# An eight-block transformer kernel: self-attention's projections ahead, norms chunk by chunk, a difference on TensorE

## The chip, the cores and the metric

The kernel runs on the 8 cores of one Trainium2 chip. Four cores share a batch entry of 1024 tokens; each core answers for 256 tokens of the output. The cores do not speak to each other: what needs all 1024 tokens (the first layer) is computed by every core for itself. The metric is the device time in microseconds of the slowest core. Before the change it is 626.89 us, the median of 3 runs (626.42 to 628.12).

## The reference, cut to what matters

Eight residual blocks in a row on x of 2 x 1024 x 256, in float32. The change touches the first two and the last.

```python
# block 1: a decoder layer on tgt = layernorm(x); its self-attention is masked to the diagonal
sa = v @ sa_out_w.T + sa_out_b          # the softmax over one key is 1
x = _ln(tgt + sa, ln1_g, ln1_b)
ca = cross_attention(x, memory)          # 8 heads, 77 keys
x = _ln(x + ca @ mha_out_w.T + mha_out_b, ln2_g, ln2_b)
ff = relu(x @ lin1_w.T + lin1_b) @ lin2_w.T + lin2_b
x = _ln(x + ff, ln3_g, ln3_b)
# block 2: layernorm, self-attention with 32 heads of 8 features over 1024 keys, then experts by position
q, k, v = (xn @ w for w in (wq, wk, wv))
o = softmax(q @ k.T / sqrt(8)) @ v @ wo + x
# blocks 3 to 7: cross-attention and mixtures of 8 experts, untouched
# block 8 (last): GELU as straight lines between 33 points, everything rounded to 1/256
h = float2fix(x @ w1 + b1, 8)
y = jnp.interp(h, _PWL_X, _PWL_Y)        # steps of 1/4 between -4 and 4
out = float2fix(float2fix(y, 8) @ w2 + b2, 8)
```

## The kernel before, in words

Activations lie with features on the partitions, as two halves of 128 (KD = 2) by tokens. The program has five regions, run one after the other: a (block 1 and the two norms of block 2, all 1024 tokens), s (self-attention and the experts by position), b, c, d (blocks 3 to 8). In a region every part hands each engine its instructions in the order of a list of parts, and engines meet only by semaphores. So the order written is the order run on each engine, and a region ends for all engines when the last is done. All DMAs are issued from SyncE, in order.

Region a works in four chunks of 256 tokens. `layer_norm` takes means by a matmul with a matrix of 1/256 (L243), VectorE subtracts (L286), ScalarE squares (L304), TensorE averages again (L253), ScalarE takes logarithm and exponential for the inverse root (L310, L315), VectorE scales (L291) and applies the gain to the upper features (L294), ScalarE to the lower (L319). A norm with a projection in front does it first (L234), and VectorE adds bias and residual (L275). Each of these steps runs over all four chunks before the next one starts. The diagonal self-attention needs one product of two weights, formed on TensorE (L344, L348) and taken out of PSUM by ScalarE (L354, L357) after the first norm. `cross_attention` computes keys and values of the context (L494 to L503), then all queries (L518), then a pipeline of score, turn and value steps for 8 units of 128 queries. Between parts stand eight `hold_clock` matmuls (L172), whose results nobody reads.

Region s: float32 values are split into a high part that TensorE takes at its quicker format and a low rest. `self_attention` projects half the keys, half the queries, the other half of each (L1424, L1432), picks the rows of the first head group by a matmul, and sends the split queries and keys to DRAM and back for the other seven groups, in two trips (groups 1 to 3 and 4 to 7), so that they come to lie 32 rows apart. A unit is one matmul of 512 keys (L1408) and one maximum on VectorE (L1600); 16 units make a group. The first 20 units and a transposition of the maxima stand ahead of the first score step; values (L1457) are projected between them. Then 64 steps follow: scores (L1498), exponential on ScalarE (L1551), values times probabilities (L1484), two units further on. A projection out (`linear`, L394) and the experts by position end the region.

Region d ends with `fixed_point_network`: 8 hidden blocks in 4 units of 512 columns. VectorE rounds, finds the quarter below, ScalarE evaluates GELU at it and at the next one, VectorE takes the difference (L1124), multiplies by the position (L1127), adds (L1131), rounds (L1136); TensorE projects out (L1084) unit by unit.

## Time and profile before

| | |
|---|---|
| median of 3 runs | 626.89 us |
| profiled execution, whole / span of its slowest core | 624.33 us / 621.5 us |
| spans of the 8 cores | 619.1 to 621.5 us |
| busy: TensorE, VectorE, ScalarE, GpSimd | 94%, 63%, 54%, 26% |
| mean granted TensorE clock of the slowest core | 0.988 |
| region a / s / b to d | to 162.6 / to 305 / to 621.5 us |

The durations all come from the one profiled execution; its span begins with the first instruction and ends with the last. A matmul of float32 stands as two records, so a count of 32 records is 16 matmuls. Records of matmuls overlap, so the length of a merged row divided by its count is the time that one costs in a stream; the longer single durations contain the way through the array. The clock is given as a share of 2.4 GHz: 1.00 is the upper level, 0.50 the lower (1.2 GHz), and values between are stretches with some of each.

### The profile page before, as it was taken

The numbers are of one execution on the slowest core, as the hardware profiler recorded it, in microseconds if no ns is written. First come the engines' busy times: TensorE is split into PE (matmuls) and PEld (weight loads), VectorE is DVE, ScalarE is ACT, GpSimd is POOL, SyncE is SP. The second block draws the span as 40 slices with busy tenths as digits, with TensorE's granted clock in tenths as the row PEclk, the third lists the DMA queues.
The fourth block names the chain that finished last, engine by engine and source line by source line (L and its number), as shares of the span: only waits on it lengthen the run. The fifth ranks groups of instructions, "written<-read, shape, count | busy, mean of one in ns | idle before, by whom it ended". The sixth has DMA issues, their size and how long they took to land. (4 is left out here: it accounts for less than half of the span.)

```text
span 621.5 us, 12067 instructions; the slowest of 8 cores (619.1 to 621.5 us)
## 1 busy us (share of the span) xinstructions
PE 584.0 (94%) x4692; PEld 479.8 (77%) x4692; DVE 393.0 (63%) x816; ACT 334.8 (54%) x644; POOL 162.8 (26%) x143
## 2 busy tenths in 40 slices
PE   7999899999799999998989999999899999999887
PEld 6776689997456444446868999999678999997686
DVE  3347561777678999941274567677647577766657
ACT  4075545324525777785355756662367676744560
POOL 0200006000200000000001879990006699840000
PEclk9799999999899999998999999999999999999999
DMA  8850000400277200000594396654200885400000
GB/s 224 244 163 2 2 1 3 134 2 1 72 200 248 68 1 2 1 2 1 163 309 86 111 296 206 211 196 137 85 2 2 276 269 200 137 1 2 1 1 17
DMA packets 43837, 63.37 MB, mean 102 GB/s; under 512 B 7715, under 2 KB 36230, under 8 KB 43462
## 3 DMA queue, kind: packets, MB, share of 16 engines
q1 hardware_dynamic: 43782, 62.62, 33.3%
q8 instruction: 37, 0.61, 0.4%
q14 instruction: 18, 0.15, 0.1%
HBM read 58.87 MB, written 5.05 MB: 103 GB/s over the span
## 5 line engine op out<-in xcount | busy, mean ns | idle before, releaser
L916 POOL TENSOR_TENSOR f_w1l<-raw,f_w1h 128x512 fp32r<-128x512 f32 x56 | 70.6, 1294 | 84.5 <-ACT f_w1h L880 84.4
L1600 DVE TENSOR_REDUCE self_mp<-ps 128x1 f32<-128x512 f32 x128 | 81.2, 685 | 5.5 <-PE ps L1408 3.0
L1551 ACT ACTIVATE self_pr<-ps 128x1024 f32<-128x1024 f32 x64 | 65.3, 1024 | 26.3 <-PE ps L1498 26.3
L963 DVE CAST f_hh<-ps 128x256 fp32r<-128x256 f32 x112 | 47.3, 422 | 48.1 <-ACT ps L901 47.2
L922 POOL TENSOR_TENSOR f_w2l<-raw,f_w2h 128x512 fp32r<-128x512 f32 x56 | 72.1, 1319 | 2.9 <-ACT f_w2h L884 2.9
L798 PE MATMUL ps<-f_hh,f_w2h 128*128 128x256 f32 x224 | 63.8, 285 | 2.2 <-DVE f_hl L965 2.2
L901 ACT ACTIVATE ps<-ps,vec_sb 128x256 f32<-128x256 f32 x80 | 35.7, 448 | 54.2 <-PE ps L800 54.1
L798 PE MATMUL ps<-f_xh,f_w1h 128*128 128x256 f32 x224 | 64.4, 287 | 0.1
L799 PE MATMUL ps<-f_hl,f_w2h 128*128 128x256 f32 x224 | 63.4, 283 | 0.0
L800 PE MATMUL ps<-f_hh,f_w2l 128*128 128x256 f32 x224 | 63.4, 283 | 0.0
L799 PE MATMUL ps<-f_xl,f_w1h 128*128 128x256 f32 x224 | 63.4, 283 | 0.0
L800 PE MATMUL ps<-f_xh,f_w1l 128*128 128x256 f32 x224 | 63.3, 283 | 0.0
L965 DVE TENSOR_TENSOR f_hl<-ps,f_hh 128x256 fp32r<-128x256 f32 x112 | 47.5, 424 | 3.8
L798 PEld LDWEIGHTS ps<-f_hh,f_w2h 128*128 128x128 f32 x224 | 43.0, 192 | 3.0 <-DVE f_hl L965 3.0
L798 PEld LDWEIGHTS ps<-f_xh,f_w1h 128*128 128x128 f32 x224 | 43.0, 192 | 0.7 <-DVE f_xl L933 0.5
L799 PEld LDWEIGHTS ps<-f_xl,f_w1h 128*128 128x128 f32 x224 | 43.0, 192 | 0.1
L799 PEld LDWEIGHTS ps<-f_hl,f_w2h 128*128 128x128 f32 x224 | 43.0, 192 | 0.0
L800 PEld LDWEIGHTS ps<-f_hh,f_w2l 128*128 128x128 f32 x224 | 43.0, 192 | 0.0
L800 PEld LDWEIGHTS ps<-f_xh,f_w1l 128*128 128x128 f32 x224 | 43.0, 192 | 0.0
L1484 PE MATMUL ps<-self_pr,self_vg 128*16 128x256 f32 x512 | 39.8, 384 | 1.2 <-ACT self_pr L1551 0.6
L1498 PEld LDWEIGHTS ps<-self_qm,self_kk 32*128 32x128 f32 x256 | 18.9, 183 | 26.3 <-issue 22.1
L1408 PE MATMUL ps<-self_kk,self_qg 32*128 32x512 f32 x128 | 39.1, 453 | 0.1
(341 smaller groups left out, 1272.6 us busy)
## 6 DMA issues: line engine op xcount, KB each, us to landing
raw<-in_f_w SPq DMA_DIRECT2D x38, 1024.0 KB, 10.3
raw<-in_fa_w SPq DMA_DIRECT2D x2, 1024.0 KB, 9.1
self_kk<-self_keys SPq DMA_DIRECT2D x1, 2048.0 KB, 11.3
bias_table<-bias_by_offset SPq DMA_DIRECT2D x2, 616.0 KB, 7.6
x_all<-in_xT SPq DMA_DIRECT2D x2, 512.0 KB, 5.9
square_a_sb<-in_square_a SPq DMA_DIRECT2D x1, 1024.0 KB, 12.0
square_slots<-in_square_s SPq DMA_DIRECT2D x1, 1024.0 KB, 15.5
self_keys<-in_keys_pad SPq DMA_DIRECT2D x1, 1024.0 KB, 15.3
```

The costliest lines, as they stand in the source:

```text
L798: pe.matmul(out, st_h, mv_h, start=first, stop=False)
L799: pe.matmul(out, st_h, mv_l, start=False, stop=False)
L800: return pe.matmul(out, st_l, mv_h, start=False, stop=last)
L901: act.activation(full, full, func, bias=bias).then_inc(h_raw, 1)
L916: pool.tensor_tensor(piece1(w1l[:, s], q), piece1(raw1(e), q), piece1(w1h[:, s], q).bitcast(F32), ALU.subtract).then_inc(w1_split, 1)
L922: pool.tensor_tensor(piece2(w2l[:, s], q), piece2(raw2(e), q), piece2(w2h[:, s], q).bitcast(F32), ALU.subtract).then_inc(w2_split, 1)
L963: dve.tensor_copy(hh[:, f % RING, :], full).then_inc(h_high, 1)
L965: dve.tensor_tensor(hl[:, f % RING, :], full, hh[:, f % RING, :].bitcast(F32), ALU.subtract).then_inc(h_split, 1)
L1408: mm = pe.matmul(to, qg[of_head(j), g, i * P:(i + 1) * P], kk[of_head(j), g, half * BANK:(half + 1) * BANK], start=True, stop=True)
L1484: mm = pe.matmul(m.ps[ROWS * j:ROWS * j + COLS, 4, 0:TB], vg[:, kc, g * HG + j, :], pr[:, step // 2 % 2, kc % 2, j, :], start=kc == 0, sto ...
L1551: act.activation(pr[:, step // 2 % 2, :, heads[0]:heads[0] + 2, :].rearrange("p k h q -> p h k q"), m.ps[:, 2 * (step % 2):2 * (step % 2) ...
L1600: dve.tensor_reduce(mp[:, g % 2, i, j, half:half + 1], source, AX, ALU.max).then_inc(misc_free, 1)
```

## The change

Line numbers below with L and a row of an engine are those of the program they stand in, before or after.

- Queue: the vectors and the two weights of the diagonal attention are sent ahead of the second half of x; the product of the weights stands between the first two and the last two means of the first norm, and VectorE takes it out.
- Norms with a projection over four chunks go chunk by chunk: projection of chunk s, mean of s - 1, variance of s - 2, and the like on the other engines.
- Cross-attention of region a: queries 0 and 1, keys and values of the context, scores 0, queries 2, scores 1, queries 3. Holds before the sixth turn and at the end.
- The queries and half the keys of self-attention are projected at the end of region a, into banks 4 to 7, from which the next region takes them. The cast of the picks is done by ScalarE in region a. The value chunks are projected in pairs per bank, the first four ahead of the units, the rest and the other keys between units. Three trips through DRAM; the weights of region b are asked for after the trips.
- Holds at the end of self-attention.
- Fixed-point network: difference as two matmuls into one bank (minus identity times low, identity times high), VectorE multiplies out of PSUM; holds in other places.

```diff
@@ layer_norm @@
     def tensor(pe):
         if linear_of:
...
+            if width == TA:
+                for step in range(len(chunks) + 2):
+                    if step < len(chunks):
+                        project(pe, w, step)
+                    if 1 <= step <= len(chunks):
+                        mean_of(pe, step - 1)
+                    if step >= 2:
+                        variance_of(pe, step - 2)
+                return
...
     def vector(dve):
+        if linear_of and width == TA:
+            for step in range(len(chunks) + 3):
+                if step < len(chunks):
+                    prepare(dve, step)
+                if 1 <= step <= len(chunks):
+                    centre(dve, step - 1)
+                if step >= 3:
+                    scale(dve, step - 3)
+                    gain_high(dve, step - 3)
+            return
...
     def scalar(act):
+        if linear_of and width == TA:
+            for step in range(len(chunks) + 2):
+                if step < len(chunks):
+                    square_of(act, step)
+                if 1 <= step <= len(chunks):
+                    act.wait_ge(var, step)
+                    act.activation(rs[:, step - 1, :], m.ps[:, step - 1, 0:CW], ACT.Ln, bias=m.eps[:, 0:1]).then_inc(log, 1)
+                    act.wait_ge(log, step)
+                    act.activation(rs[:, step - 1, :], rs[:, step - 1, :], ACT.Exp, scale=-0.5).then_inc(rstd, 1)
+                if step >= 2:
+                    gain_low(act, step - 2)
+            return
@@ cross_attention @@
+        queries_of(0)
         if width == TA:
+            queries_of(1)
+            banks_free(pe)
+            keys_of_context(pe)
+            values_of_context(pe)
+            pe.wait_ge(diag, KD)
+            pe.wait_ge(kv_evac, KD + share)
+            for n in range(2):
+                pe.wait_ge(q_evac, KD)
+                scores_of(n)
+                queries_of(n + 2)
             pe.wait_ge(q_evac, NCW * KD)
...
+            if n == NU and width == TA:
+                pe.wait_ge(s_sub, NU - 1)
+                hold_clock(pe, m, 4, 0)
...
+        if width == TA:
+            hold_clock(pe, m, 7, 0)
@@ fixed_point_network @@
-        hold_clock(pe, m, 6, 7)
+
+        def difference(u):
+            if u >= 2:
+                pe.wait_ge(prod, u - 1)
+            pe.wait_ge(g_low, u + 1)
+            pe.matmul(m.ps[:, 6 + u % 2, :], negative[:, :], low[:, u], start=True, stop=False)
+            pe.wait_ge(g_high, u + 1)
+            pe.matmul(m.ps[:, 6 + u % 2, :], m.ident[:, :], high[:, u], start=False, stop=True).then_inc(diff, 1)
+
+        pe.wait_ge(negated, 1)
+        difference(0)
+        hold_clock(pe, m, 5, 7)
+        difference(1)
+        pe.wait_ge(h_evac, NF)
         for u in range(NU):
-            if u >= 1:
-                hold_clock(pe, m, 6 if u < NU - 1 else 2, 7)
+            hold_clock(pe, m, 3, 3, TB)
             pe.wait_ge(hidden, u + 1)
...
+            if u + 2 < NU:
+                difference(u + 2)
...
         def to_product(u):
-            dve.wait_ge(g_low, u + 1)
-            dve.wait_ge(g_high, u + 1)
-            dve.tensor_tensor(high[:, u], high[:, u], low[:, u], ALU.subtract).then_inc(diff, 1)
             dve.wait_ge(rest, u + 1)
             dve.wait_ge(diff, u + 1)
-            dve.tensor_tensor(high[:, u], value[:, u], high[:, u], ALU.mult).then_inc(prod, 1)
+            dve.tensor_tensor(high[:, u], value[:, u], m.ps[:, 6 + u % 2, :], ALU.mult).then_inc(prod, 1)
@@ project_ahead (new), self_attention @@
+    def tensor(pe):
+        wk, wq = (m.weight(pe, "s", f"w{w}") for w in "kq")
+        src_ready(pe, TB)
+        for j in range(KD):
+            for k in range(KD):
+                mm = pe.matmul(m.ps[:, QUERIES_AHEAD + j, 0:TB], wq[:, k, j * P:(j + 1) * P], src[:, k, 0:TB], start=k == 0, stop=k == KD - 1)
+            mm.then_inc(projected, 1)
+        for half in range(2):
+            src_ready(pe, (half + 1) * BANK)
...
+        pe.wait_ge(projected, KD + 2)
...
-    TRIPS = [(1, 4), (4, 8)]
+    TRIPS = [(1, 2), (2, 4), (4, 8)]
...
         send(0)
+        send(1)
+        fetch_queries(0)
         fetch_keys(0)
-        fetch_queries(0)
+        fetch_queries(1)
         fetch_keys(1)
-        send(1)
-        fetch_queries(1)
+        send(2)
+        fetch_queries(2)
         fetch_keys(2)
...
-        keys_of(0)
-        queries_of(0)
-        pe.wait_ge(vector_set, 1)
+        values_of(0)
+        values_of(1)
         pick_first()
-        queries_of(1)
-        keys_of(1)
+        values_of(2)
+        values_of(3)
...
         values(STEPS - 1)
+        hold_clock(pe, m, 3, 3)
         for job in misc_steps[-1]:
             do(job)
+        hold_clock(pe, m, 3, 3)
...
         mm.then_inc(t_full, 1)
+        hold_clock(pe, m, 5, 3)
@@ region a @@
-            r.run([first, exponentials_table(), Part(sync=load_rest), n0, there, sv, n1,
-                   smalls_there, xa, n2, Part(gpsimd=shift_x), held, fa, n3, held, n4, held])
+            ahead = project_ahead(r, m, u, n4.ready)
+            r.run([first, exponentials_table(), Part(sync=load_rest), n0, vectors, n1,
+                   there, smalls_there, xa, n2, Part(gpsimd=shift_x), held, fa, Part(scalar=cast_picks), n3, held, n4, ahead])
```

TensorE at the second projected norm, between the end of cross-attention and the first expert; before:

```order
L234 MATMUL ps<-n_all,square_a_sb 128x256 x16
L243 MATMUL ps<-n_all,mean_w 128x256 x8
L253 MATMUL ps<-sq_a,mean_w 128x256 x8
L172 MATMUL ps<-ones,mean_w 128x128 x8
L820 MATMUL ps<-n_all,raw_0 128x256 x6
```

The same place now (L231 projection, L238 mean, L244 variance):

```order
L172 MATMUL ps<-ones,mean_w 128x128 x7
L231 MATMUL ps<-n_all,square_a_sb 128x256 x8
L238 MATMUL ps<-n_all,mean_w 128x256 x2
L231 MATMUL ps<-n_all,square_a_sb 128x256 x4
L238 MATMUL ps<-n_all,mean_w 128x256 x2
L244 MATMUL ps<-sq_a,mean_w 128x256 x2
L231 MATMUL ps<-n_all,square_a_sb 128x256 x4
L238 MATMUL ps<-n_all,mean_w 128x256 x2
L244 MATMUL ps<-sq_a,mean_w 128x256 x2
L238 MATMUL ps<-n_all,mean_w 128x256 x2
L244 MATMUL ps<-sq_a,mean_w 128x256 x4
L172 MATMUL ps<-ones,mean_w 128x128 x8
```

The work is the same; means and variances moved in between the projections, and the eight holds still stand behind all of it.

TensorE at the head of region s, from the region's first instruction to the first units; before:

```order
L1424 MATMUL ps<-u,square_slots 128x512 x4
L1432 MATMUL ps<-u,square_slots 128x256 x2
L1441 MATMUL ps<-self_kh,self_picks 128x512
L1442 MATMUL ps<-self_kl,self_picks 128x512
L1441 MATMUL ps<-self_kh,self_picks 128x512
L1442 MATMUL ps<-self_kl,self_picks 128x512
L1444 MATMUL ps<-self_qh,self_picks 128x256
L1445 MATMUL ps<-self_ql,self_picks 128x256
L1432 MATMUL ps<-u,square_slots 128x256 x2
L1424 MATMUL ps<-u,square_slots 128x512 x4
L1408 MATMUL ps<-self_kk,self_qg 128x512 x2
L1457 MATMUL ps<-square_slots,u 128x256 x2
```

Now, from two rows ahead of the region's border (L1366 queries, L1371 keys), then values (L1567), picks and units (L1526):

```order
L1366 MATMUL ps<-u,square_slots 128x256 x4
L1371 MATMUL ps<-u,square_slots 128x512 x4
L106 UNCONDITIONAL_BRANCH
L121 UNCONDITIONAL_BRANCH
L1567 MATMUL ps<-square_slots,u 128x256 x4
L1552 MATMUL ps<-self_kh,picks_sb 128x512
L1553 MATMUL ps<-self_kl,picks_sb 128x512
L1552 MATMUL ps<-self_kh,picks_sb 128x512
L1553 MATMUL ps<-self_kl,picks_sb 128x512
L1555 MATMUL ps<-self_qh,picks_sb 128x256
L1556 MATMUL ps<-self_ql,picks_sb 128x256
L1567 MATMUL ps<-square_slots,u 128x256 x4
```

All queries and the first keys have left the region; four value chunks came ahead of the first unit, the other keys went behind it.

TensorE at the end of the fixed-point network, behind the hidden matmuls; before:

```order
L1073 MATMUL ps<-n,raw_2 128x256 x16
L172 MATMUL ps<-ones,mean_w 128x128 x6
L1084 MATMUL ps<-f_h,raw_2 128x256 x4
L172 MATMUL ps<-ones,mean_w 128x128 x6
L1084 MATMUL ps<-f_h,raw_2 128x256 x4
```

Now, to the second output group (L1156 and L1158 differences, L1171 output):

```order
L1156 MATMUL ps<-f_low,f_negative 128x512
L1158 MATMUL ps<-f_high,ident_sb 128x512
L172 MATMUL ps<-ones,mean_w 128x128 x5
L1156 MATMUL ps<-f_low,f_negative 128x512
L1158 MATMUL ps<-f_high,ident_sb 128x512
L172 MATMUL ps<-ones,mean_w 128x128 x3
L1171 MATMUL ps<-f_h,raw_2 128x256 x4
L1156 MATMUL ps<-f_low,f_negative 128x512
L1158 MATMUL ps<-f_high,ident_sb 128x512
L172 MATMUL ps<-ones,mean_w 128x128 x3
L1171 MATMUL ps<-f_h,raw_2 128x256 x4
```

Each of the four differences is two matmuls of 512 columns, and two of them stand between output groups.

## Rows read from the trace of the kernel before

**Rows 1.** The page of the slowest core: span, and busy time of TensorE.

```profile
span 621.5 us, 12067 instructions; the slowest of 8 cores (619.1 to 621.5 us)
PE 584.0 (94%) x4692; PEld 479.8 (77%) x4692; DVE 393.0 (63%) x816; ACT 334.8 (54%) x644; POOL 162.8 (26%) x143
```

**Rows 2.** Engine windows: stretch, length, busy us of five engines, PEclk, DMA share, GB/s.

```profile
16.70:20.70 4.00, 4.00 (x12) 3.09 (x12) 0.00 (x0) 0.80 (x3) 3.63 (x2) 0.50 0.97 288
...
163.00:166.80 3.80, 3.73 (x5) 1.63 (x6) 3.75 (x2) 0.05 (x1) 3.74 (x2) 0.55 0.59 129
...
192.70:262.00 69.30, 69.24 (x697) 32.31 (x696) 65.81 (x125) 50.34 (x54) 0.00 (x0) 1.00 0.13 40
...
285.50:287.00 1.50, 1.41 (x8) 1.44 (x9) 0.29 (x1) 1.25 (x1) 0.00 (x0) 0.69 0.00 0
...
592.00:596.50 4.50, 3.92 (x34) 3.62 (x32) 1.97 (x6) 2.62 (x7) 0.00 (x0) 1.00 0.00 0
```

**Rows 3.** Instructions in order: start, duration, engine, line, operation, idle before. Start.

```profile
8.88 1.99 PE L243 MATMUL ps<-x_all,mean_w 128*128 128x256 f32 x8 [1.29 <-DMA x_all<-in_xT]
...
15.98 1.45 PE L344 MATMUL ps<-vec_sb,square_v_sb 128*128 128x1 f32 x8 [1.65 <-issue]
...
21.52 8.00 PE L234 MATMUL ps<-n_all,t 128*128 128x256 f32 x32 [0.47 <-ACT t L357]
...
49.43 1.30 PE L532 MATMUL ps<-xa_k_diag,xa_qT 128*128 128x308 f32 x4 [0.69 <-DVE xa_sc L665]
```

**Rows 4.** In order of time, second projected norm up to the first expert.

```profile
76.02 7.14 PE L234 MATMUL ps<-n_all,square_a_sb 128*128 128x256 f32 x32 [1.49 <-DVE n_all L680]
...
84.86 0.63 ACT L304 ACTIVATE sq_a<-n_all 128x512 f32<-128x512 f32 x1 [9.44 <-DVE n_all L286]
...
88.76 0.41 ACT L315 ACTIVATE rs_a<-rs_a 128x256 f32<-128x256 f32 x1
...
89.91 1.95 PE L172 MATMUL ps<-ones,mean_w 128*128 128x128 f32 x16
...
91.74 2.86 PE L820 MATMUL ps<-n_all,raw 128*128 128x256 f32 x12
```

**Rows 5.** In order of time, into the self-attention block.

```profile
158.92 2.14 ACT L319 ACTIVATE u<-u,vec_sb 128x256 f32<-128x256 f32 x4
...
161.90 0.69 DVE L299 TENSOR_TENSOR n_all<-n_all,n_own_rs 128x512 f32<-128x512 f32 x1 [0.83 <-ACT n_own_rs L323]
...
162.88 3.52 POOL L1561 MEMSET self_vg<- 128x4096 f32 x1 [58.74 <-POOLq L106]
...
162.91 3.75 DVE L1566 CAST self_picks<-picks_sb 32x512 fp32r<-32x512 f32 x1 [0.32 <-PEq L106]
...
171.71 3.60 PE L1424 MATMUL ps<-u,square_slots 128*128 128x512 f32 x8
...
175.23 0.50 PE L1408 MATMUL ps<-self_kk,self_qg 32*128 32x512 f32 x2
...
176.58 2.47 DVE L1600 TENSOR_REDUCE self_mp<-ps 128x1 f32<-128x512 f32 x4
...
192.68 0.50 PE L1498 MATMUL ps<-self_qm,self_kk 32*128 32x256 f32 x4
```

**Rows 6.** In order of time, the projection out of self-attention.

```profile
285.59 3.33 PE L394 MATMUL ps<-t,square_slots 128*128 128x128 f32 x16 [0.78 <-ACT t L1558]
```

**Rows 7.** In order of time, the fixed-point network.

```profile
603.55 1.50 PE L172 MATMUL ps<-ones,mean_w 128*128 128x128 f32 x12
...
604.03 0.68 DVE L1124 TENSOR_TENSOR f_high<-f_high,f_low 128x512 f32<-128x512 f32 x1
...
604.82 0.69 DVE L1127 TENSOR_TENSOR f_high<-f_value,f_high 128x512 f32<-128x512 f32 x1
...
616.38 1.99 PE L1084 MATMUL ps<-f_h,raw 128*128 128x256 f32 x8
```

**Rows 8.** DMA issues: out<-in, engine, operation, count, KB each, us to landing.

```profile
self_qg<-self_queries SPq DMA_DIRECT2D x1, 384.0 KB, 7.8
```

More of the change, by code:

```diff
@@ L175, in layer_norm @@
 def layer_norm(r, m, name, src, dst, width, src_ready, gain=None, shift=None, linear_of=None, plus=None, plus_ready=always, plus_gain=None,
-               meanwhile=None, behind=None, then=None, prepared=False, again=None):
+               meanwhile=None, behind=None, between=None, then=None, prepared=False, again=None):
     CW = chunk_of(width)
@@ L222, in there, with project @@
             src_ready(eng, (c + 1) * CW)
+    def project(pe, w, c):
+        operand, operand_ready, _, _ = linear_of
+        operand_ready(pe, (c + 1) * CW)
+        if c >= 2:
+            pe.wait_ge(ready, per * (c - 1))
+        for j in range(KD):
+            for k in range(KD):
+                mm = pe.matmul(m.ps[:, 4 + KD * (c % 2) + j, 0:CW], w[:, k, j * P:(j + 1) * P], operand[:, k, at(c)],
+                               start=k == 0, stop=k == KD - 1)
+        mm.then_inc(projected, 1)
@@ L224, in tensor, with mean_of, variance_of @@
+    def mean_of(pe, c):
+        there(pe, c)
+        for k in range(KD):
+            mm = pe.matmul(m.ps[:, c, 0:CW], m.mean_w[:, :], src[:, k, at(c)], start=k == 0, stop=k == KD - 1)
+        mm.then_inc(mean, 1)
+    def variance_of(pe, c):
+        pe.wait_ge(squared, c + 1)
+        for k in range(KD):
+            mm = pe.matmul(m.ps[:, c, 0:CW], m.mean_w[:, :], sq[:, c, k, :], start=k == 0, stop=k == KD - 1)
+        mm.then_inc(var, 1)
     def tensor(pe):
         if linear_of:
-            operand, operand_ready, weight, _ = linear_of
+            _, _, weight, _ = linear_of
@@ L227, in tensor @@
             w = weight.get(pe) if isinstance(weight, Part) else m.weight(pe, *weight)
-            for c in chunks:
-                operand_ready(pe, (c + 1) * CW)
-                if c >= 2:
-                    pe.wait_ge(ready, per * (c - 1))
-                for j in range(KD):
-                    for k in range(KD):
-                        mm = pe.matmul(m.ps[:, 4 + KD * (c % 2) + j, 0:CW], w[:, k, j * P:(j + 1) * P], operand[:, k, at(c)],
-                                       start=k == 0, stop=k == KD - 1)
-                mm.then_inc(projected, 1)
@@ L240, in tensor @@
+            hold_clock(pe, m, 3, 3)
         for c in chunks:
-            there(pe, c)
-            for k in range(KD):
-                mm = pe.matmul(m.ps[:, c, 0:CW], m.mean_w[:, :], src[:, k, at(c)], start=k == 0, stop=k == KD - 1)
-            mm.then_inc(mean, 1)
+            mean_of(pe, c)
+            if between and c == 1:
+                between.tensor(pe)
         if meanwhile:
@@ L250, in tensor @@
         for c in chunks:
-            pe.wait_ge(squared, c + 1)
-            for k in range(KD):
-                mm = pe.matmul(m.ps[:, c, 0:CW], m.mean_w[:, :], sq[:, c, k, :], start=k == 0, stop=k == KD - 1)
-            mm.then_inc(var, 1)
+            variance_of(pe, c)
         if behind:
@@ L362, in get @@
         return w
-    part.tensor, part.scalar, part.get = tensor, scalar, get
+    part.tensor, part.vector, part.get = tensor, vector, get
     return part
@@ L500, in values_of_context, with queries_of @@
         for k in range(KD):
[L501 removed]
+            mm = pe.matmul(m.ps[0:S2, VALUE_BANK, 0:D], ctxT[:, k, :], wv[:, k, :], start=k == 0, stop=k == KD - 1 and bv is None)
         if bv:
[L503 removed]
+            mm = pe.matmul(m.ps[0:S2, VALUE_BANK, 0:D], m.ones[0:1, 0:S2], small[bv][:, :], start=False, stop=True)
         mm.then_inc(kv_full, 1)
     def tensor(pe):
[L507 to L509 removed]
         wq = m.weight(pe, name[1], "wq")
[L512 removed]
+        def queries_of(c):
             src_ready(pe, (c + 1) * CW)
```

263 lines of the change are left out of this document (150 added, 113 removed).

## The prediction

> **What bounds the kernel now.** I read the page's busy shares first, then the engine windows stage by stage, then the instructions in order of time at every place that the diff touches. TensorE is busy 94% of the 621.5 us span [rows 1], so outside a few gaps an edit pays only if it takes matmul time away, lets matmuls start earlier, or makes them run at the full clock. The reader should see four places. At the start the granted clock is at its lower level (0.50, 1.2 GHz) from 16.7 to 20.7 us [rows 2], while the product of two weights is formed; the first projection (16 matmuls of 256 columns, 32 records) then takes 8.00 us [rows 3] where the same 16 take 7.14 us later [rows 4]. At the head of the self-attention block the clock is again low (0.55) [rows 2], nothing is projected yet, and 29.8 us pass from the block's first instruction at 162.9 to the first score matmul at 192.68 [rows 5]. Between 192.7 and 262 VectorE is busy 65.81 of 69.30 us [rows 2] with its maxima, one per unit, four of them in 2.47 us [rows 5] and 128 in all: it sets the pace there and nothing in that loop is edited. At the end the fixed-point network is paced by VectorE: its operations stand end to end, TensorE waits for it and fills the gaps with idle matmuls [rows 7].
>
> **Start, first projected norm, cross-attention.** The weight product moves between the first two means of the first norm. Its weights go ahead of the second half of x in the queue, so I let them land at 9.3, a little after the second half does now (8.88) [rows 3]. Its small matmuls took 1.3 us; the four big ones fill most of the 4.0 us stretch at the low clock [rows 2]. TensorE idles before it (7.2 to 9.3) as it did before the fall at 15.98, so I charge the low clock again: product done 14.3, the last two means 16.1, variances 19.6, and the first projection starts when chunk 0 is scaled, about 20.1 instead of 21.52, this time warm, which gives back 8.00 − 7.14 = 0.9 more. That is 2.3 us ahead. It is spent inside the stage. Projection, mean and variance cost TensorE 16 × 0.43 + 8 × 0.43 + 8 × 0.43 = 13.8 us in either order. What grows is the end of the chunk loop: ScalarE's in-order list now puts the gain of chunk 0 and the logarithm and exponential of chunk 1 (0.54, and about 0.4 each) before the square of chunk 3 (0.63) [rows 4, 5], so the last variance waits some 1.1 us. Then queries 0 and 1, keys and values run (6.1 us), and scores 0 must wait until ScalarE has evacuated keys, values and the first queries (about 1.6 us), since it takes them in that order. ScalarE also evacuates all four chunks of queries before its first exponential, so the two score sets done early buy nothing there. I get scores 2 at 50.2 against 49.43 [rows 3], half of it made up by the exponentials that are ready for two units at once: scores 4, and with it the steady part (3.1 us a unit, TensorE-bound), +0.3 us. Bounds: −3 if the product runs at the full clock and everything stays in step, +1.5 if the weights land at 11.
>
> **Second projected norm.** Before: 76.02 to the first expert matmul at 91.74, 15.7 us [rows 4]. After: 13.8 us of matmuls, about 0.4 of small waits, 1.1 for the last variance as above, then the eight clock-holding matmuls (1.95 us) [rows 4], which formerly covered the wait for the norm and now stand behind it bare: 17.1. +1.4 us; bounds +0.5 and +2. The holds after cross-attention fill a wait that is there already (1.49 us).
>
> **Head of self-attention, the main gain.** Two query projections and half the keys move into the block before: 1.7 + 3.5 us (four 512-column matmuls take 3.60 [rows 5]). They start when chunk 0 of the norm has its gain, 158.92 + 0.54 + 0.2 = 159.7, and end at 164.9, so the block now ends with TensorE and no longer with VectorE at 162.59: the next one starts 2.4 us later, at 165.3. From there: ScalarE copies two key halves and two query parts (165.3 to 167.1), VectorE's differences follow (to 168.2), TensorE forms two value chunks (to 167.3), picks to 168.6, two more value chunks to 170.6, first unit at 170.6. Before it was 175.23: it stood behind both key projections, the second of them alone 3.60 us. The 3.75 us cast of the picks goes to a ScalarE that is idle. Then 18 units at 0.65 are 11.6, the two memsets 0.75, two key differences 1.4, the maxima and the turn 0.8, stalls 0.3: first scores at 186.4 against 192.68. Behind the old first unit VectorE still had to finish key differences until 176.6 [rows 5], which is why the gain grows from 4.6 to 6.3. For the first trip's data I take 0.3 off: **−6.0 us**, bounds −4.5 (unit gain alone) and −7.5. This passes through undiminished, since the whole unit chain of VectorE shifts with it.
>
> At the head GpSimd still fills half the value buffer. The old row has VectorE's cast of 512 columns at 3.75 us, ending when GpSimd's 3.52 us fill ends [rows 2, 5], the only such pair here. If VectorE's new first operations were held as that cast was, the picks would end 0.4 us later behind value chunks that hide most of it. The Trainium skill (SBUF — State Buffer, "Who interferes with whom") says that a VectorE operation with at most one SBUF input outside its two-port modes does not contend with GpSimd, while copies and casts can block; by that rule the differences read from PSUM are not held, and the sum keeps its 6.0; no row here shows that case.
>
> **Behind the attention.** The projection out of it takes 3.33 us for 16 records of 128 columns [rows 6] at a granted clock of 0.69 in its first stretch [rows 2]; eight holds, also 16 records of 128 columns but at the full clock, take 1.95 [rows 4]. The change puts 3, 3 and 5 holds (0.22 us each) into the waits of the last 3 us. Between 592 and 596.5 such holds keep the clock at 1.00 [rows 2]. If they do here, 1.4 is gained, 0.1 lost to the last five overrunning: −1.3; bounds +0.3 and −1.6.
>
> **Fixed-point network.** VectorE loses four subtractions, 0.68 us and a gap each (604.03 to 604.82) [rows 7]: −3.2 if nothing else were late. TensorE gains eight matmuls of 512 columns, 0.86 us each by the key projection [rows 5] = 6.9 us. Add up its list from 603.55, where it is free: 6.9 differences, 5 + 12 holds × 0.22 = 3.7, and three output groups ahead of the last, 3 × 1.73 = 5.2: the last group starts at 619.3. It starts at 616.38 now [rows 7]. Every wait in that list is met early (the first hidden unit at 607.5, the last difference needs gelus done at 610.1), so the list itself is the bound: the first product waits until 605.6 (it began at 604.82), the third until 612.5, the last until 616.6. **+2.9 us**; bounds +2 (a few records overlap) and +4.
>
> **Sum.** 0.3 + 1.4 − 6.0 − 1.3 + 2.9 = −2.7 us. The profiled execution took 624.33, 2.83 of it outside the span, so 621.6; its own distance to the median of the runs, 626.89 − 624.33 = 2.56, is kept: 624.2.
>
> **Rivals.** (1) The network is shortened as its VectorE rows suggest: TensorE's waits in front of its output groups hide the differences. The total would be 0.3 + 1.4 − 6.0 − 1.3 − 3.2 = −8.8, 618.1. Against it: 17.5 us of list in 15 us of time. (2) Slower: the first trip's data comes late. Twelve sends now stand in SyncE's queue ahead of the first fetch instead of three to six, and a 384 KB fetch of queries took 7.8 us [rows 8]. Unit 16 may start as late as 183.7 unharmed. My fetch goes out at 177 and lands at 182; if the queue reaches it only at 181.7 and it again takes 7.8, it lands at 189.5, costs 5.8, and the sum is +3.1, 630.0. It turns the sign from 186.4 on. For it: that 7.8 is the only such landing seen under load. Against it: the 1 MB prefetch of the next block no longer competes, and the trip is a third as large. (3) The clock does not play along: the gap of 1.8 us before the projections ahead lets it fall (+1.7, as 0.86 us a matmul at the low level), and the holds fail to keep it later (+1.3): −2.7 + 3.0 = +0.3, 627.2. For it: it fell after a gap of 1.65 us at the start [rows 2, 3]; against: it stayed up over 1.49 before 76.02. (4) The start stays warm and the stages mesh as intended, 3.3 better: −6.0, 620.9.
>
> **How the numbers follow.** Chances: forecast 0.60, (1) 0.07, (2) 0.09, (3) 0.13, (4) 0.11. A difference below 0.3%, 1.9 us, is what a measurement cannot tell from none. The forecast's own unknowns span 621.5 to 626.5, of which four fifths lie below 625.0. Faster: 0.60 × 0.8 + 0.07 + 0.11 = 0.66; same: 0.60 × 0.2 + 0.13 = 0.25; slower: 0.09. The range leaves (1) and most of (2) outside: 619.8 to 627.5.
>
> **What would show it.** The first unit of self-attention near 170.6 plus what the stages before have lost (about 1.7), first scores 6 us earlier than 192.7; the first expert matmul near 93.4; the projection out at clock 1.00 in about 1.9 us; TensorE without idle time from the network's first difference to its last output group, VectorE waiting for it before the third and fourth product. The forecast is wrong if TensorE has gaps there, if unit 16 waits for a DMA, or if the first expert matmul comes before 91.7.

## The result, and the profile after

The changed kernel took 635.99 us (median of 5 runs, 633.71 to 644.15), the kernel before 627.01 (5 runs, 626.42 to 628.12) on the same chip. The ratio is 1.0139, with a 95% interval of 1.0111 to 1.0166. The forecast was 624.2, in a range of 619.8 to 627.5, so it missed by 11.8 us, and on the wrong side of no change.

The first view to read is the list of cores, since the time is that of the slowest one. Changed kernel, profiled execution (633.71 us): core, time from its first to its last instruction, mean granted clock of TensorE.

```profile
core 0: 631.7 us, clock 0.970
core 1: 619.6 us, clock 0.986
core 2: 621.8 us, clock 0.985
core 3: 617.6 us, clock 0.991
core 4: 616.6 us, clock 0.997
core 5: 618.6 us, clock 0.994
core 6: 617.1 us, clock 0.995
core 7: 615.0 us, clock 0.998
```

Before, all eight stood between 619.1 and 621.5 [rows 1]. Now five cores are below all of these, and one is 10 us slower than the next slowest. The four other executions show the same with other cores in that place: core 3 with 634.0 and core 7 with 628.8 in one, core 0 with 637.7 in another, while the six or seven others stay at 615.9 to 621.7; then cores 1 and 2 with 633.0 and 631.6, and core 1 with 642.2. So the question is not what the change does to a core, but what it does to one of eight. (With any kernel, pairs of neighbouring cores run 15 us or more longer together in some executions, and so the ratios, and the times named below where nothing else is said, leave out executions in which one die ends over 1% after the other at a lower clock, or which lie over 1.5% above the fastest.)

Core 0 is followed through its block of self-attention. Changed kernel, core 0, TensorE and the DMA issues of SyncE in order of time; the columns are start, duration, engine, line, operation, idle time before.

```profile
176.52 2.60 SPq L1482 DMA_DIRECT2D self_queries<-self_qh  x2
179.16 0.57 SPq L1482 DMA_DIRECT2D self_queries<-self_ql  x1
179.78 0.45 SPq L1487 DMA_DIRECT2D self_qg<-self_queries  x1
180.27 0.43 SPq L1492 DMA_DIRECT2D self_kk<-self_keys  x1
...
185.24 0.50 PE L1526 MATMUL ps<-self_kk,self_qg 32*128 32x512 f32 x1
...
188.32 0.76 PE L1526 MATMUL ps<-self_kk,self_qg 32*128 32x512 f32 x1 [2.58 <-DMA self_kk<-self_keys]
189.02 2.08 PE L1567 MATMUL ps<-square_slots,u 128*128 128x256 f32 x4
191.02 0.79 PE L1526 MATMUL ps<-self_kk,self_qg 32*128 32x512 f32 x1
...
196.22 0.79 PE L1612 MATMUL ps<-self_qm,self_kk 32*128 32x256 f32 x4
```

The fetch of the first trip's keys leaves at 180.27, behind the second trip's sends, and unit 16, the first unit that uses what the first trip brings, waits 2.58 us for it and starts at 188.32. Behind the wait everything takes nearly double: the two matmuls of a value chunk (four records) 2.08 us, which took 1.13 before it, a unit 0.79 instead of 0.50. Engine windows of the same core: stretch, length, busy us of PE, PEld, DVE, ACT, POOL, granted clock, DMA share, GB/s.

```profile
170.00:186.00 16.00, 15.67 (x53) 7.87 (x51) 13.28 (x25) 3.76 (x7) 0.77 (x2) 1.00 0.42 115
186.00:188.00 2.00, 0.00 (x0) 0.00 (x0) 0.88 (x3) 0.00 (x0) 0.00 (x0) 0.86 0.99 336
188.00:201.00 13.00, 12.68 (x42) 8.55 (x42) 5.66 (x9) 2.65 (x3) 0.00 (x0) 0.50 0.74 267
204.00:262.00 58.00, 57.95 (x586) 26.09 (x588) 55.42 (x107) 42.73 (x46) 0.00 (x0) 1.00 0.11 39
```

In the 2 us in which TensorE does nothing the clock falls, and for 13 us it stands at 0.50, the lower level (1.2 GHz). The wait costs 2.6 us, what follows it more. From the first unit (173.79) to the first scores (196.22) core 0 needs 22.4 us. Cores 3, 4, 6 and 7, which never wait for the trip, need 15.9 to 16.2; cores 1, 2 and 5 wait 0.4, 0.4 and 0.3 us, keep their clock and need 16.7 or 16.8. Core 5 issued its fetch no earlier than core 0, at 180.1, but its keys landed 4.8 us later and not 7.9.

Set against core 4, which shows neither trouble, core 0 ends 15.1 us later. It is 1.6 late at its first unit (173.8 against 172.2), 8.1 at its first scores (196.2, 188.1), 10.2 at the first expert product (293.9, 283.7), 15.2 at the network's first matmul (603.9, 588.7). So 8.6 of 15.1 us arise between the first unit and the experts. The last 5.0 belong to something else, which core 0 shares with the cores of its die (cores 1 to 3): in expert stages the clock's row reads about 0.81 over stretches of 14 or 15 us, three of them on cores 0 and 1, two on cores 2 and 3, none on cores 4 to 7. Two of core 0's:

```profile
373.00:388.00 15.00, 15.00 (x115) 15.00 (x115) 9.51 (x24) 8.79 (x20) 12.90 (x11) 0.82 0.70 224
497.00:511.00 14.00, 14.00 (x108) 14.00 (x107) 9.57 (x25) 8.77 (x18) 11.26 (x10) 0.81 1.01 355
```

Whether these stretches come from the change is a question for the runs below, as is whether the gap or the late data is what costs. The other stages look as forecast. Core 0, the projection out of self-attention with its clock-holding matmuls ahead, and the last products of the fixed-point network:

```profile
290.35 1.28 PE L172 MATMUL ps<-ones,mean_w 128*128 128x128 f32 x10
291.46 1.95 PE L455 MATMUL ps<-t,square_slots 128*128 128x128 f32 x16
...
621.90 1.02 PE L1156 MATMUL ps<-f_low,f_negative 128*128 128x512 f32 x2
622.76 1.02 PE L1158 MATMUL ps<-f_high,ident_sb 128*128 128x512 f32 x2
623.62 0.83 PE L172 MATMUL ps<-ones,mean_w 128*128 128x128 f32 x6
623.89 0.69 DVE L1214 TENSOR_TENSOR f_high<-f_value,ps 128x512 f32<-128x512 f32 x1 [2.24 <-PE ps L1158]
624.29 1.89 PE L1171 MATMUL ps<-f_h,raw 128*128 128x256 f32 x8
```

The projection takes 1.95 us where it took 3.33 [rows 6]. From the network's first difference on, no row of TensorE has an idle time before it, and VectorE waits 2.24 us for a difference that was its own before [rows 7].

### The profile page after: what moved, and what is told of

It is laid out like the page before. It is cut to its first block and busy times, and to the rows that moved or that the text cites. A ratio compares the mean times of both kernels' runs of the same rounds, so it can differ in the third digit from the quotient of the medians.

```text
span 631.7 us, 12132 instructions; the slowest of 8 cores (615.0 to 631.7 us)
## 1 busy us (share of the span) xinstructions
PE 599.2 (95%) x4718; PEld 490.1 (78%) x4718; DVE 390.9 (62%) x815; ACT 334.3 (53%) x638; POOL 161.7 (26%) x143
## 5 line engine op out<-in xcount | busy, mean ns | idle before, releaser
L1722 DVE TENSOR_REDUCE self_mp<-ps 128x1 f32<-128x512 f32 x128 | 80.9, 683 | 12.7 <-PE ps L1526 10.2
L872 PEld LDWEIGHTS ps<-f_hh,f_w2h 128*128 128x128 f32 x224 | 44.3, 198 | 1.1 <-DVE f_hl L1039 1.1
L872 PEld LDWEIGHTS ps<-f_xh,f_w1h 128*128 128x128 f32 x224 | 44.5, 198 | 0.7 <-DVE f_xl L1007 0.5
L873 PEld LDWEIGHTS ps<-f_xl,f_w1h 128*128 128x128 f32 x224 | 44.5, 199 | 0.2
L874 PEld LDWEIGHTS ps<-f_xh,f_w1l 128*128 128x128 f32 x224 | 44.4, 198 | 0.0
L874 PEld LDWEIGHTS ps<-f_hh,f_w2l 128*128 128x128 f32 x224 | 44.3, 198 | 0.0
L873 PEld LDWEIGHTS ps<-f_hl,f_w2h 128*128 128x128 f32 x224 | 44.3, 198 | 0.0
L1526 PE MATMUL ps<-self_kk,self_qg 32*128 32x512 f32 x128 | 41.2, 469 | 2.7 <-DMA self_kk<-self_keys 2.6
L172 PEld LDWEIGHTS ps<-ones,mean_w 128*128 128x128 f32 x264 | 36.8, 211 | 6.5 <-issue 4.7
L172 PE MATMUL ps<-ones,mean_w 128*128 128x128 f32 x264 | 40.4, 300 | 1.2 <-DVE quarters_off L1889 1.2
```

Source lines behind the costliest of these rows:

```text
L172: pe.matmul(m.ps[:, bank, column:column + P], m.mean_w[:, :], m.ones[:, 0:P], start=True, stop=True)
L872: pe.matmul(out, st_h, mv_h, start=first, stop=False)
L873: pe.matmul(out, st_h, mv_l, start=False, stop=False)
L874: return pe.matmul(out, st_l, mv_h, start=False, stop=last)
L1526: mm = pe.matmul(to, qg[of_head(j), g, i * P:(i + 1) * P], kk[of_head(j), g, half * BANK:(half + 1) * BANK], start=True, stop=True)
L1722: dve.tensor_reduce(mp[:, g % 2, i, j, half:half + 1], source, AX, ALU.max).then_inc(misc_free, 1)
```

## The experiments

The theory that went into them: the first trip's data lands close to the moment at which unit 16 wants it, on one core of eight it is late, the wait lets the clock fall, and the slowest core is the time. Its rivals: the stretches at 0.81; lateness itself and not the clock; one bad chip; the network. In what follows "spans" are the cores' times from first to last instruction, and a run's time is some 2 us above its slowest span. Means over the eight cores of a profiled run are worked out from the first starts of each line.

**The first trip's fetches ahead.**

```diff
         send(0)
-        send(1)
         fetch_queries(0)
         fetch_keys(0)
+        send(1)
         fetch_queries(1)
```

> The changed kernel, but the first trip's two fetches (queries and keys of self-attention's units 16 onward) are issued right behind the first trip's sends, ahead of the second trip's sends. Theory: the loss is one core on which the first trip lands too late, which leaves TensorE without work for some 2 us before unit 16 and lets the clock fall; with the fetches issued some 1 to 3 us sooner no core waits there, every core's span is 615 to 622 us, the time about 622 to 624 us, ratio to before 0.990 to 0.996. Rival A (it is the second trip or the queue as a whole that is late): the late core stays, 633 us or more. Rival B (the stretches at granted clock 0.81 in the expert stages cost the time): the time stays above 630 us, since nothing there is edited.

Measured: 620.0, 621.1 and 621.5 us, with all 24 spans between 613.1 and 619.5. Every execution of the kernel before that was measured beside it had such a pair of slow cores, so there is no ratio. No single core was late, and on no core did unit 16 wait. Kernel with the fetches ahead, core 1, the same places:

```profile
175.98 0.43 SPq L1492 DMA_DIRECT2D self_kk<-self_keys  x1
...
185.82 0.50 PE L1526 MATMUL ps<-self_kk,self_qg 32*128 32x512 f32 x1
186.25 0.49 PE L172 MATMUL ps<-ones,mean_w 128*128 128x128 f32 x2
186.58 0.38 PE L1530 MATMUL ps<-ident_sb,self_mt 128*128 128x128 f32 x2
...
188.81 0.50 PE L1612 MATMUL ps<-self_qm,self_kk 32*128 32x256 f32 x4
```

The fetch stands 3 us behind the first unit (172.9) instead of 6.5, and its 512 KB landed in 3.9 us. All eight cores need 15.9 us from the first unit to the first scores. Moving one line takes away the loss, and rival A falls. The changed kernel itself was not run on this chip, but the fetches ahead give the same on a second one (below). Rival B isn't tested here: nothing in the expert stages was edited, and yet they read 1.00 on all cores. The control decides on it.

**The control.** No edit, another chip.

> The changed kernel, unedited, on another chip, as the control for the runs with one edit. Theory (the first trip lands near the moment unit 16 needs it, on every core, and now and then too late): in nearly every run one or two single cores are 10 us or more above the others, not both cores of a pair together, and the time is above 630 us. Rival (the late cores belonged to that one chip or hour): all cores 615 to 622 us as in the run with the fetches ahead, time 622 to 624 us.

Measured: 633.69 us in the median against 626.2, ratio 1.0108 (1.0039 to 1.0176); runs of 636.8, 634.5, 632.9 and 628.6, in which the slowest core was 3, 7, 3 and 5 with spans of 634.8, 632.5, 630.9 and 626.6. In the last of these three cores stood between 623.0 and 626.6, less than the 10 us above the others that I had expected; the three other executions are as expected. Core 3 of the profiled run:

```profile
185.27 0.50 PE L1526 MATMUL ps<-self_kk,self_qg 32*128 32x512 f32 x1
189.16 0.46 PE L1526 MATMUL ps<-self_kk,self_qg 32*128 32x512 f32 x1 [3.39 <-DMA self_kk<-self_keys]
```

```profile
210.00:220.00 10.00, 10.00 (x70) 3.71 (x70) 6.62 (x11) 5.39 (x6) 0.00 (x0) 0.50 0.11 37
220.00:230.00 10.00, 10.00 (x88) 4.29 (x88) 7.89 (x17) 5.62 (x6) 0.00 (x0) 0.79 0.01 2
230.00:240.00 10.00, 9.98 (x106) 4.57 (x102) 9.51 (x20) 7.93 (x9) 0.00 (x0) 1.00 0.01 2
```

The same wait for the same keys, and here the clock stays at its lower level until about 224: into the loop whose pace VectorE sets at the full clock. VectorE is busy 6.62 of 10 us there instead of 9.5, so at the lower level TensorE sets it. From its first unit to the experts this core takes 128.2 us where core 4 takes 111.5: 16.7 more, of which 3.4 are the wait and 13.3 the clock. And no core of this run has a stretch at 0.81, while the slowdown is the same: the 0.81 rows are not its cause.

**Holds ahead of the wait.** The order of fetches is that of the change; TensorE gets something to do before unit 16.

```diff
                 elif n % UNITS == 0:
+                    if n == UNITS:
+                        pe.wait_ge(vector_set, 2)
+                        hold_clock(pe, m, 16, 4, TB)
                     pe.wait_ge(q_in[trip_of[g]], 16)
```

> The changed kernel with its order of fetches, but 16 clock-holding matmuls of 256 columns run on TensorE before it waits for the first trip ahead of unit 16. The trip lands as late as before. Theory (a wait of 2 to 3 us is multiplied by the clock that it lets fall): the core whose trip is late still waits, at most 2 to 5 us, but its clock stays up, so no core reaches 12 us more than the others; the holds themselves cost every core 0 to 3 us; the time is 623 to 628 us. Rival (the lateness itself, not the clock, costs the 12 us): the late core stays at 630 us or more.

Measured: 623.7 to 625.5 us, spans 616.4 to 623.5, no late core. In the profiled run unit 16 starts right behind the holds (3.84 us on core 1), with no wait shown on any core, and first unit to first scores is 20.1 us, 4.2 more than with the fetches ahead; the expectation had 0 to 3. The first trip's keys were late here too. Core 1:

```profile
179.42 0.45 SPq L1492 DMA_DIRECT2D self_kk<-self_keys  x1
...
184.10 3.84 PE L172 MATMUL ps<-ones,mean_w 128*128 128x128 f32 x32
187.86 0.50 PE L1529 MATMUL ps<-self_kk,self_qg 32*128 32x512 f32 x1
```

The fetch landed 7.1 us after it was issued, at 186.5, which is 2.4 us after the moment (184.10) at which TensorE was through with unit 15; on core 2 it was 1.6 us late, on the six others in time. All eight need the same 20.1 us, and the clock's mean is 0.996 or more on all. So a transfer that is 2.4 us late costs nothing beyond the holds, while the bare wait of 2.58 us cost core 0 of the changed kernel 6.5 us up to its first scores and more behind them. Lateness alone isn't what costs. What the holds can't show, since they cover the wait, is that a gap alone is enough; that is the next run.

**A gap without late data.** To the kernel with the fetches ahead a wait is added that has nothing to do with a transfer: GpSimd fills part of a buffer that is written again later.

```diff
                 elif n % UNITS == 0:
+                    if n == UNITS:
+                        pe.wait_ge(v_set, 3)
...
+        pool.wait_ge(misc_full, 16)
+        pool.memset(pr...[:, 0:3072], 0.0).then_inc(v_set, 1)
```

> The kernel with the first trip's fetches ahead (no core waits for the trip), but TensorE must wait before unit 16 for a GpSimd memset of 3072 elements per partition that starts when unit 15 is done: a gap of some 2.7 us without any late transfer. The memset touches only a buffer that is written again later. Theory (the gap lets the clock fall, and the unit loop at the low clock takes some 10 us more): clock 0.50 behind the gap for 10 us or more on most cores, first score matmul 22 us or more behind the first unit instead of 15.9, every core 10 to 14 us longer, time 631 to 636 us. Rival (a gap costs its own length and the late core had another cause): 18.5 us from first unit to first scores, time near 624 us.

> As the run with the long gap, with a memset of 1024 elements: a gap of some 1.0 us. Theory (short gaps are only paid once, as the 0.3 to 0.4 us waits of three cores of the changed kernel were): clock stays at 1.00, first scores 16.5 to 17.2 us behind the first unit, time 622 to 624 us. If already this gap lets the clock fall, 631 us or more.

Measured, long gap: TensorE idle for 2.82 or 2.83 us on all eight cores, first scores 21.3 to 22.7 us behind the first unit on all eight, where 15.9 stood without the gap. The clock fell on every core. Core 0, and core 6 further on:

```profile
183.12 0.76 PE L1528 MATMUL ps<-self_kk,self_qg 32*128 32x512 f32 x1 [2.82 <-issue]
183.81 2.08 PE L1569 MATMUL ps<-square_slots,u 128*128 128x256 f32 x4
```

```profile
188.00:262.00 74.00, 74.00 (x467) 32.57 (x470) 46.71 (x85) 34.18 (x36) 0.00 (x0) 0.50 0.27 90
262.00:275.00 13.00, 13.00 (x104) 5.24 (x100) 9.20 (x17) 6.86 (x8) 0.00 (x0) 0.57 0.01 1
275.00:290.00 15.00, 14.99 (x151) 6.72 (x146) 14.28 (x29) 10.49 (x12) 0.00 (x0) 1.00 0.00 1
```

Six cores were back at the full clock by about 200, core 3 only at 240, core 6 at 273, some 85 us after the fall; from the first unit to the experts they took 119.1 to 120.5, 134.2 and 144.6 us, against 111.5. A gap of 2.8 us so costs 8 to 33. Both executions took more than the 631 to 636 us expected, 636.3 and 650.9; in the profiled one, 650.9, core 6 sets the time. There is no ratio, and none is needed: the rows show gap and clock on each core, and the rival's 18.5 us from first unit to first scores was seen on none.

Short gap: 1.12 us on all eight cores. Cores 1, 2, 5 and 7 kept the clock and reached the first scores 17.4 or 17.5 us behind the first unit, which is the gap and a little more; on cores 0, 3, 4 and 6 it fell and they needed 20.3 to 20.9. From the first unit to the experts the four that kept it took 113.0 us, 1.5 more than without the gap, and the four that lost it 119.0 to 124.9, 7.5 to 13.4 more. Same gap, same program, no late transfer on any core: the difference is the clock. Two cores, at the same matmul:

```profile
184.32 0.46 PE L1528 MATMUL ps<-self_kk,self_qg 32*128 32x512 f32 x1 [1.12 <-DVE self_mp L1726]
184.71 1.99 PE L1569 MATMUL ps<-square_slots,u 128*128 128x256 f32 x4
```

```profile
185.91 0.46 PE L1528 MATMUL ps<-self_kk,self_qg 32*128 32x512 f32 x1 [1.12 <-DVE self_mp L1726]
186.30 1.13 PE L1569 MATMUL ps<-square_slots,u 128*128 128x256 f32 x4
```

The first is core 0, the second core 1. The time was 630.3 to 632.1 us, ratio 1.0091 (1.0060 to 1.0122), and a fourth execution, with core 2 at 633.7, took 635.8: I had expected 622 to 624. So 1.1 us is enough to lose on half the cores, and with eight cores half is as bad as all.

**The fixed-point network.** The new network alone in the kernel before:

> The kernel before with only the new fixed-point network (gelu difference and its product formed on TensorE). Theory: +2.9 us on every core, time about 630 us, ratio about 1.0046. Rival (the network's form costs nothing by itself, and what is seen after comes from earlier stages): 627 us, ratio 1.000. If the extra 512-column matmuls lower the clock of later stages nothing more is seen, since they are the last stage.

One execution is left, at 631.2 us, and none of before to set it against. From the trace: first hidden matmul to last output group takes 24.3 us (598.46 to 622.80, means over the cores), before it took 21.4 (594.99 to 616.41). The other way round, the fetches ahead and the old network, on two chips:

> As the run with the first trip's fetches ahead, and the fixed-point network as it was before the change. Theory: another 2.9 us less on every core, so spans of 612 to 619 us and a time near 620 us, ratio to before about 0.989. If the network's new form costs nothing, the time is that of the run with the fetches ahead alone.

> The kernel with the first trip's fetches ahead and the old fixed-point network, once more, as the base for the three runs beside it: every core 611 to 617 us, no single late core, time 618 to 620 us; if trip and network are the whole loss, ratio to before 0.988 to 0.992.

Measured: 618.3 and 619.1 us beside the 620.0 to 621.5 with the new network; and on a quiet chip 618.89 against 627.87, ratio 0.9864 (0.9836 to 0.9891). The stretch is back at 21.4 us. The network costs 2.9 us.

**The projected norms.** On that base, the second norm's old order, and both norms' old order (the four projections, then the four means, then the four variances):

```diff
+    piped = linear_of is not None and width == TA and name not in ('n2',)
...
-            if width == TA:
+            if piped:
```

> The base of these runs (first trip's fetches ahead, old network), with the second projected norm put back to its old order (all four projections, then all means, then all variances, with clock-holding matmuls ahead of the first expert product that lie in the wait for the norm). Theory: its chunk-by-chunk order cost 0.9 to 1.4 us, since the eight clock-holding matmuls stand bare behind it, so first expert matmul 0.9 to 1.4 us sooner after the norm's first projection and the time 617 to 618.5 us. Rival (the chunks pay by a shorter norm): time equal or up to 1 us longer.

> The base of these runs with both projected norms (the first and the second) in their old order. The product of the two weights stays between the first two means. Theory: the first one's chunks gave 0 to 2 us at the start that the stage spends again (+0.3 in the forecast's sum), so it is within 1 us of the run with only the second norm put back, 617 to 619 us. Rival (the chunked first norm is worth its 2.3 us): 619 to 621 us.

Measured: 618.80 us with the second norm put back, 619.68 with both, against 618.89: the times can't be told apart (ratios to before 0.9860, 0.9872, 0.9864, each with some 0.003 to 0.005 around it). The stages can. From cross-attention's first scores to the first expert matmul the means are 50.22 us in the base and 49.25 with the old second norm: the chunks cost 1.0. With both put back the first scores stand at 43.34 instead of 41.95: the chunks in the first norm give 1.4. I take it that the slowest core hides both, since the start spreads the cores by more; no run shows it by itself.

**A warm start.** Much of that spread comes with the clock. In the base kernel's profile cores 4 and 5 have a mean clock of 1.00 and end first (609.0 and 611.7 us); the others lose their clock once or twice in the first 50 us, and reach their first unit at 171.2 to 173.2, against 167.6 and 169.7. Core 3, in the stretch in which TensorE waits for the inputs of cross-attention's first scores (it has a loss at 10 to 20 us as well):

```profile
40.00:50.00 10.00, 8.29 (x28) 5.76 (x26) 3.96 (x6) 3.58 (x9) 0.00 (x0) 0.83 0.05 20
```

```diff
-                hold_clock(pe, m, 9, 7)
+                hold_clock(pe, m, 12, 7)
...
             if between and c == 1:
+                hold_clock(pe, m, 3, 7)
                 between.tensor(pe)
...
             values_of_context(pe)
+            hold_clock(pe, m, 5, 0)
```

> The base of these runs with more clock-holding matmuls at three waits of the start: 12 instead of 9 before x lands, 3 more before the product of the two weights, 5 before cross-attention's first scores. Theory (cores differ by 3.3 us because on about half of them the clock falls once at the start, and the slowest core counts): all cores start warm, spread between cores under 2 us, slowest span near 613 us, time 614.5 to 617 us, ratio near 0.983. Rival (the holds only delay): all cores 0.5 to 1.5 us longer, time 619 to 621 us.

Measured: 616.85, 616.87 and 617.41 us, ratio 0.9832 (0.9801 to 0.9862); spans in the profiled run 612.0 to 614.9, a spread of 2.9 us where the base had 7.4. The mean core is no faster (first unit at 171.49, against 171.39); the slow ones are. The rival's 619 to 621 us is out; but the ratio's interval overlaps the base's (0.9836 to 0.9891), so the gain of some 1.7 us rests on the spans. I had the spread too small (under 2) and the slowest span 2 us too low: core 3 still falls to 0.83 over 10 to 20 us, behind a wait of 1.27 us for the weights of the product, and core 6 to 0.91 over 20 to 40.

**The best parts together.** Fetches ahead, old network, old second norm, warm start.

> The best parts together: first trip's fetches ahead, old fixed-point network, old order of the second projected norm, more clock-holding matmuls at three waits of the start. Theory (the gains add): 1.0 us below the run with the warm start alone (617.1 us against 627.9 before), so all cores 609 to 615 us, time 615.5 to 616.5 us, ratio to before 0.980 to 0.983. Rival (the second norm's gain is lost in the spread of the cores, as between the two runs without the warm start): ratio 0.983 to 0.985.

Measured: 615.77, 615.78 and 616.83 us, against 625.1 to 627.2 before; ratio 0.9836 (0.9814 to 0.9857). The times are the theory's, the ratio is the rival's, and its interval holds that of the warm start alone; how much of the norm's 1.0 us comes through is open. All spans of the profiled run lie between 610.0 and 613.8. It beats the kernel before by 1.6% and the changed one by 2.7 to 3%, an estimate across chips (its ratio over the two ratios of the changed kernel, 1.0139 and 1.0108).

## Why the prediction was wrong, point by point

**The step that failed is the first trip's data**, in two places of the working. In the head's sum I took "0.3 off" for it, and gave its rival, number (2), a chance of 0.09. The working said "my fetch goes out at 177 and lands at 182". It went out at 176.8 to 180.3 (keys), because the second trip's three sends of queries and three of keys hold SyncE for 5.9 us (173.83 to 179.73 on core 0). And the keys are 512 KB, of which I priced only the queries; they landed after 3.9 to 8.1 us under that load. The price of the rival was too low in the same way: I let a landing at 189.5 cost 5.8 and turned the sign at 186.4. The keys landed at 188.2 on a core whose first unit stood at 173.8, which in the working's time (first unit at 170.6) is 185.0: priced at 1.3 us, and it cost 8.6. Nor was there slack. I let unit 16 start 13.1 us behind the first unit unharmed (183.7); it is wanted 11.9 behind it, and the waits of 0.3 to 0.4 us on three cores made their stretch to the first scores 0.5 to 0.9 longer. Most of the price was missing since I had kept lateness (2) and the clock (3) as two cases with a chance each, and they are one: the late transfer is what makes the gap, and the gap lets the clock fall.

**The second failure is the metric.** I worked out one core. A landing that is late on one core in eight, and moves from core to core with the execution, is late in nearly every execution of the program. A chance per core has to be turned into one for the slowest of eight before it goes into a forecast: at one core in eight, 1 − (7/8)^8 is about two thirds, if the cores are independent. Measured, one core or more was late in all nine executions of the changed kernel.

**What held.** With the fetches ahead every other term can be read, as means over the cores:

- Start, first norm, cross-attention, second norm: 1.7 late in the sum, 1.5 measured (first expert matmul 90.65 before, 92.17 in the base kernel); the second norm's own +1.4 is 1.0, the rest 0.5 where I had 0.3. The last variance waits 0.69 us for its square, not 1.1.
- Head of self-attention: −6.0 forecast. First expert matmul to first scores took 100.90 us before and 95.12 in the base kernel: −5.8. The agreement is partly luck: the terms written down behind the first unit at 170.6 (11.6, 0.75, 1.4, 0.8 and 0.3) give first scores at 185.5, not the 186.4 of the working. From first unit to first scores 15.9 us were measured, where the terms give 14.9 and the working used 15.8.
- Projection out: −1.3. It begins 3.48 us ahead of the experts before, 2.42 after: −1.1, at a clock of 1.00 and in 1.95 us, as said.
- Network: +2.9, measured +2.9. TensorE has no gap in it and VectorE waits.
- GpSimd and VectorE at the head: VectorE's two differences, read from PSUM, took 1.29 us together beside GpSimd's memset, 0.65 each, no more than its later 512-column operation from PSUM with no memset beside it (0.74). So the Trainium skill's rule (SBUF — State Buffer, "Who interferes with whom"), by which a VectorE operation of this kind isn't held, agrees with this row. Core 0 of the changed kernel:

```profile
168.42 1.81 POOL L1684 MEMSET self_vg<- 128x2048 f32 x1 [61.74 <-POOLq L106]
...
169.07 1.29 DVE L1692 TENSOR_TENSOR self_kl<-ps,self_kh 128x512 fp32r<-128x512 f32 x2 [3.74 <-ACT self_kh L1640]
...
172.31 0.74 DVE L1706 TENSOR_SCALAR self_kk<-ps,pad_ones_sb 128x512 fp32r<-128x512 f32 x1
```

**What the sum left out.** The base kernel is 9.0 us below before in the median, the forecast without the network was −5.6. By the network's first matmul the mean core is 6.5 ahead (594.99, 588.52), 1.4 of which arises between the second block's experts (287.91, 282.85) and the network. Some 1.1 of it stands in the waits of TensorE there: at the three borders between regions it waits 2.6 us before and 2.1 in the base kernel, and for VectorE's split of an expert's hidden values 1.6 and 1.0 (means over the cores). Which part of the change shortens these waits wasn't tested. The other 2.5 lie in the slowest core against the mean, and in what differs between chips.

**The signs I named.** "Unit 16 waits for a DMA" was among them and is what happened. The first unit came at 173.8 on the slowest core and at 171.62 in the mean, against 172.3; the first expert matmul at 90.5 to 94.6, on three of eight cores ahead of the 91.7 that I had named as a sign of being wrong (it says that the charge of a cold start doesn't hold for every core, and it wasn't what failed); rival (4) was right for some of the cores, and of no use, since the others set the time.

## What to carry to other kernels

Before a wait is moved, ask what TensorE does in it: a wait that is filled with matmuls costs about their length (4.2 us for 3.84 us of them here), a bare one of 1 to 3 us can cost several times that, since what follows it runs at the lower clock. Issue the fetch that is wanted next before the sends of what is wanted later, though the queue looks idle enough. And on a program of eight cores read the list of cores first, and price a step by its worst core: a small chance per core is a likely loss in the time.

## What the runs showed of the hardware

- TensorE's clock fell in a gap of 1.12 us on four of eight cores and stayed on the other four, at the same matmul of the same program. Gaps of 0.3 to 0.4 us let it stand on three cores, gaps of 2.58, 2.82 and 3.39 us let it fall on every core that had one (one, eight and one).
- Once fallen in this loop, it came back after 10 to 14 us on most cores, after some 31 to 34 us on three, and after 55 and 85 us on one each.
- A 512 KB fetch of keys between DRAM and SBUF landed in 3.7 to 4.9 us on the eight cores on which it went ahead of the second trip's sends, and in 3.9 to 8.1 us behind them (sixteen cores of two profiled executions).
- The 0.81 rows in the expert stages appeared on all four cores of one die on one chip (core 0: 5.0 us in all), and on no core of the same kernel on another, nor in the profiled executions of the kernel before, of the fetches ahead and of the base kernel. What calls them up wasn't tried.
